# Fp16 halves in place of fp32 operands in an RWKV block's mixing products

### What is the reference?

```python
# x: (4, 1024, 128); all W: (128, 128)
xx = jnp.concatenate([jnp.zeros_like(x[:, :1]), x[:, :-1]], axis=1)
xk = x * time_mix_k + xx * (1.0 - time_mix_k)      # likewise xv, xr
k = jnp.einsum('btc,dc->btd', xk, W_key)           # likewise v, r
sr = jax.nn.sigmoid(r)
w = -jnp.exp(time_decay)
wkv = _wkv(w, time_first, k, v)                    # a scan over t
att = jnp.einsum('btc,dc->btd', sr * wkv, W_output)
x = _layernorm(x + att)
# then x = _layernorm(x + shared experts + routed experts (top 2 of 8))
```

### What does the change do?

x is split into an fp16 high half (ScalarE: x times 16, rounded) and an fp16 low half (VectorE: x times 16 minus the high half). The mixing weights are split the same way, once, with a scale of 64. Each fp32 matmul of the mixing products becomes three fp16 matmuls: high by high, low weights by high x, high weights by low x. In the output, x is added by two fp16 matmuls with a scaled identity in place of one fp32 matmul; the product with `gated` stays fp32. The scale of 1024 is taken out in the exponentials, in `neg_w`, `first_s` and `out_w`. The load of x now waits for the low half (`x_low`) of the chunk that used the buffer, and the high half of a chunk for the output product that used its `xs2` buffer.

```diff
 def load_chunk(c):
-                    sp.wait_ge(att_ready, c.n - 1)
+                    sp.wait_ge(x_low, c.n - 1)
...
 def mix_x(c, i, bank, ready):
-                nc.tensor.matmul(bank, att_w[:, i, 0, :], xt[c.par][:, 1:CH + 1], start=True, stop=False)
-                nc.tensor.matmul(bank, att_w[:, i, 1, :], xt[c.par][:, 0:CH], start=False, stop=True).then_inc(ready, 1)
+                for old in range(2):
+                    for k, (w, s) in enumerate(((0, 0), (1, 0), (0, 1))):
+                        mm = nc.tensor.matmul(bank, att_w[:, w, i, old, :], xs2[c.par][:, s, 1 - old:1 - old + CH],
+                                              start=(old == 0 and k == 0), stop=(old == 1 and k == 2))
+                mm.then_inc(ready, 1)
...
 def attend_out(c):
-                    nc.tensor.matmul(o, gated[:, t * P:(t + 1) * P], att_raw[:, 3, :], start=(t == 0), stop=False, skip_group_check=True)
-                    mm = nc.tensor.matmul(o, xt[c.par][:, 1 + t * P:1 + (t + 1) * P], ident, start=False, stop=True,
-                                          skip_group_check=True)
+                    nc.tensor.matmul(o, gated[:, t * P:(t + 1) * P], out_w[:, :], start=(t == 0), stop=False, skip_group_check=True)
+                    for s in range(2):
+                        mm = nc.tensor.matmul(o, xs2[c.par][:, s, 1 + t * P:1 + (t + 1) * P], ident_x[:, :], start=False,
+                                              stop=(s == 1), skip_group_check=True)
...
 def mix_k(c):
-                pe.wait_ge(xt_in[c.par], c.half * 16 + 16)
+                pe.wait_ge(x_low, c.n + 1)
...
 # ScalarE
+            def high_x(c):
+
+                act.wait_ge(xt_in[c.par], c.half * 16 + 16)
+                if not (isinstance(c.half, int) and c.half == 0):
+                    act.wait_ge(att_ready, c.n - 1)
+                nc.scalar.activation(xs2[c.par][:, 0, 0:CH + 1], xt[c.par][:, :], ACT.Copy, scale=SI).then_inc(x_high, 1)
...
 # ScalarE's step, behind the last GELUs of q
+                if k is not None:
+                    high_x(k)
                 if c is not None:
                     normalise(c)
...
 # ScalarE's start
             nc.scalar.activation(decay[:, :], vec[:, 0:1], ACT.Exp).then_inc(decay_done, 1)
+            high_x(Chunk(0, 0))
+            high_x(Chunk(0, 1))
             first_relus(0)
...
 # VectorE
+            def low_x(c):
+
+                dve.wait_ge(x_high, c.n + 1)
+                v.scalar_tensor_tensor(out=xs2[c.par][:, 1, 0:CH + 1], in0=xt[c.par][:, :], scalar=SI,
+                                       in1=xs2[c.par][:, 0, 0:CH + 1], op0=ALU.mult, op1=ALU.subtract).then_inc(x_low, 1)
...
 # VectorE's step
                 if q is not None:
                     gaps(q)
+                if k is not None:
+                    low_x(k)
                 if c is not None:
                     split_rows(c)
...
 # VectorE's start
+            def split_weights(lo, hi):
+                part = slice(lo, hi)
+                for i in range(lo, hi):
+                    counted(v.tensor_scalar(att_f[:, i, 0, :], att_raw[:, i, :], mix_s[:, i:i + 1], None, ALU.mult))
+                    counted(v.tensor_scalar(att_f[:, i, 1, :], att_raw[:, i, :], one_minus[:, i:i + 1], None, ALU.mult))
+                dve.wait_ge(prep, count[0])
+                counted(v.tensor_copy(att_w[:, 0, part, :, :], att_f[:, part, :, :]))
+                dve.wait_ge(prep, count[0])
+                counted(v.tensor_tensor(att_w[:, 1, part, :, :], att_f[:, part, :, :], att_w[:, 0, part, :, :], ALU.subtract))
+
+            split_weights(0, 1)
+            low_x(Chunk(0, 0))
+            split_weights(1, 3)
...
             scan_max(Chunk(0, 0))
+            low_x(Chunk(0, 1))
```

More of the change, by code:

```diff
@@ L43 @@
 SX = 64.0
+SI = 16.0
+SK = SW * SI
 SH = 16.0
@@ L101, in build @@
         att_raw = sb("att_raw", [P, 4, C])
+        mix_s = sb("mix_s", [P, 3])
         one_minus = sb("one_minus", [P, 3])
-        att_w = sb("att_w", [P, 3, 2, C])
+        first_s = sb("first_s", [P, 1])
+        att_f = sb("att_f", [P, 3, 2, C])
+        att_w = sb("att_w", [P, 2, 3, 2, C], F16)
+        out_w = sb("out_w", [P, C])
+        ident_x = sb("ident_x", [P, C], F16)
         decay = sb("decay", [P, 1])
@@ L115, in build @@
         xt = [sb(f"xt{i}", [P, CH + 1]) for i in range(2)]
+        xs2 = [sb(f"xs2_{i}", [P, 2, CH + 2], F16) for i in range(2)]
         state = [sb(f"state{i}", [P, 3, CH + 1]) for i in range(2)]
@@ L230, in build @@
         decay_done = sem("decay_done")
+        x_high = sem("x_high")
+        x_low = sem("x_low")
         prep = sem("prep")
@@ L510, in _ @@
             mix_k(Chunk(0, 1))
+            pe.wait_ge(prep, PREP_MIX + 4)
             step(Chunk(0, 0), None, Chunk(0, 1), Chunk(1, 0))
@@ L612, in exps_state @@
             def exps_state():
-                nc.scalar.activation(expd[:, :, 0, :], relu[:, :, 0, :], ACT.Exp, scale=-1.0).then_inc(exp_state, 1)
+                nc.scalar.activation(expd[:, :, 0, :], relu[:, :, 0, :], ACT.Exp, scale=-1.0 / SK).then_inc(exp_state, 1)
             def exps_out():
-                nc.scalar.activation(expd[:, :, 1, :], relu[:, :, 1, :], ACT.Exp, scale=-1.0).then_inc(exp_out, 1)
+                nc.scalar.activation(expd[:, :, 1, :], relu[:, :, 1, :], ACT.Exp, scale=-1.0 / SK).then_inc(exp_out, 1)
             def gates(c):
                 act.wait_ge(r_ready, c.n + 1)
-                nc.scalar.activation(exp_r[:, :], R, ACT.Exp, scale=-1.0).then_inc(gate_done, 1)
+                nc.scalar.activation(exp_r[:, :], R, ACT.Exp, scale=-1.0 / SK).then_inc(gate_done, 1)
             def high_weights(c):
@@ L654, in shared_gelu, with step @@
                 nc.scalar.activation(HID[f % 4], FCB[f % 2], ACT.Gelu, scale=1.0 / (SW * SX)).then_inc(hid_done, 1)
-            def step(c, q, n):
+            def step(c, q, n, k):
                 if q is not None:
@@ L693, in _ @@
             gates(Chunk(0, 0))
-            step(Chunk(0, 0), None, Chunk(0, 1))
-            step(Chunk(0, 1), Chunk(0, 0), Chunk(1, 0))
+            step(Chunk(0, 0), None, Chunk(0, 1), Chunk(1, 0))
+            step(Chunk(0, 1), Chunk(0, 0), Chunk(1, 0), Chunk(1, 1))
             with act.Fori(1, CHUNKS // 2 - 1) as h:
[L697 to L701, removed]
+                step(Chunk(h, 0), Chunk(h - 1, 1), Chunk(h, 1), Chunk(h + 1, 0))
+                step(Chunk(h, 1), Chunk(h, 0), Chunk(h + 1, 0), Chunk(h + 1, 1))
+            step(LAST0, Chunk(CHUNKS // 2 - 2, 1), LAST1, None)
+            step(LAST1, LAST0, None, None)
+            step(None, LAST1, None, None)
             act.wait_ge(gap_done, CHUNKS)
@@ L786, in scan_max @@
                                        op0=ALU.add, op1=ALU.subtract).then_inc(diff_done, 1)
-                v.scalar_tensor_tensor(out=diff[:, 1, :], in0=K, scalar=vec[:, 1:2], in1=S[:, 0, 0:CH],
+                v.scalar_tensor_tensor(out=diff[:, 1, :], in0=K, scalar=first_s[:, 0:1], in1=S[:, 0, 0:CH],
                                        op0=ALU.add, op1=ALU.subtract).then_inc(diff_done, 1)
@@ L1093, in _ @@
             dve.wait_ge(att_in, 32)
-            counted(v.tensor_scalar(one_minus[:, :], vec[:, 2:5], -1.0, 1.0, ALU.mult, ALU.add))
+            counted(v.tensor_scalar(one_minus[:, :], vec[:, 2:5], -SW, SW, ALU.mult, ALU.add))
+            counted(v.tensor_scalar(mix_s[:, :], vec[:, 2:5], SW, None, ALU.mult))
+            counted(v.tensor_scalar(first_s[:, :], vec[:, 1:2], SK, None, ALU.mult))
             dve.wait_ge(prep, count[0])
[L1096 to L1100, removed]
+            def split_weights(lo, hi):
[8 more added lines that the diff above has]
+            split_weights(0, 1)
+            assert count[0] == PREP_K
+            low_x(Chunk(0, 0))
+            split_weights(1, 3)
             assert count[0] == PREP_MIX
+            counted(v.tensor_scalar(out_w[:, :], att_raw[:, 3, :], 1.0 / SK, None, ALU.mult))
             dve.wait_ge(decay_done, 1)
-            counted(v.tensor_scalar(neg_w[:, :], decay[:, :], -1.0, None, ALU.mult))
+            counted(v.tensor_scalar(neg_w[:, :], decay[:, :], -SK, None, ALU.mult))
             dve.wait_ge(prep, count[0])
@@ L1107, in _ @@
             scan_max(Chunk(0, 0))
+            low_x(Chunk(0, 1))
             dve.wait_ge(consts_in, 48)
+            counted(v.tensor_scalar(ident_x[:, :], ident_h, 1.0 / SI, None, ALU.mult))
             dve.wait_ge(shared_in, 48)
@@ L1349, in _ @@
                 first_results(n)
-PREP_K, PREP_MIX, PREP_ALL = 7, 11, 18
+PREP_K, PREP_MIX, PREP_ALL = 11, 17, 26
 def kernel(**inputs):
```

### Where does the old version spend its time?

The page is one execution under the profiler, slowest core; times in us unless marked ns, Lnnn a source line. Parts: engine busy times, 40 slices in busy tenths (PEclk is TensorE's granted clock), DMA queues, the critical chain, the costliest instruction groups (busy, mean ns, idle before and its releaser), DMA issues.

```text
span 417.6 us, 9468 instructions
## 1 busy us (share of the span) xinstructions
PE 305.5 (73%) x2760; PEld 236.1 (57%) x2761; DVE 310.5 (74%) x860; ACT 226.6 (54%) x378; POOL 224.2 (54%) x266
## 2 busy tenths in 40 slices
PE   3646979799797997997768549998998989940000
PEld 1233665685655766574565439887997979830000
DVE  2897987969998888887775507676776767725995
ACT  1606628547485762859535337675675657630064
POOL 0220416636366471665846605677676887764820
PEclk9966969979999998999998959999999999985555
DMA  7202021031110302100001921322232232208323
GB/s 235 79 0 76 2 75 40 13 96 33 58 51 19 97 29 75 36 16 25 28 13 46 146 64 55 91 81 81 67 91 69 71 86 78 69 6 278 124 84 119
DMA packets 29530, 29.27 MB, mean 70 GB/s; under 512 B 4396, under 2 KB 25133, under 8 KB 29376
## 3 DMA queue, kind: packets, MB, share of 16 engines
q1 hardware_dynamic: 24960, 20.51, 17.9%
q0 software_dynamic: 4544, 8.44, 6.6%
HBM read 17.22 MB, written 12.62 MB: 71 GB/s over the span
## 4 chain that ended last, share of the span: by engine, by line
PE 38%; DVE 29%; POOL 11%; issue 10%; DMA 8%; ACT 2%; SPq 1%; POOLq 0%; DVEq 0%; ACTq 0%
PE ps L551 13%; PE ps L567 13%; POOL sorted_x L1276 8%; DVE inverse L833 5%; DMA sorted_x<-rows,slot 3%; PE ps L455 3%; DVE gated L839 3%; DVE relu L1162 3%; PE ps L529 2%; DMA xt<-in_xT 2%; DVE both L825 2%; DVE bst L1169 2%; PE ps L410 1%; PE ps L465 1%; PE ps L446 1%
## 5 line engine op out<-in xcount | busy, mean ns | idle before, releaser
L1314 POOL DMA_INDIRECT routed_y<-ys,unit_id x78 | 82.2, 1054 | 23.1 <-issue 22.0
L1276 POOL DMA_INDIRECT sorted_x<-rows,slot x64 | 67.6, 1057 | 18.9 <-issue 18.9
L455 PEld LDWEIGHTS ps<-sh_raw,hid 128*128 128x128 f32 x512 | 68.9, 201 | 13.9 <-ACT hid L654 4.6
L654 ACT ACTIVATE hid<-ps 128x512 f32<-128x512 f32 x64 | 37.4, 597 | 68.6 <-PE ps L446 68.5
L455 PE MATMUL ps<-sh_raw,hid 128*128 128x128 f32 x512 | 70.7, 286 | 2.4 <-ACT hid L654 2.4
L1142 DVE TENSOR_SCALAR hid_h<-hid 128x512 f16<-128x512 f32 x78 | 34.1, 437 | 45.3 <-ACT hid L719 45.3
L551 PE MATMUL ps<-x1t,rt_w 128*128 128x256 f16 x468 | 59.0, 277 | 1.7 <-issue 1.2
L567 PE MATMUL ps<-rt_w,hid_h 128*128 x624 | 57.4, 219 | 0.1
L1144 DVE SCALAR_TENSOR_TENSOR hid_l<-hid,hid_h 128x512 f16<-128x512 f32 x78 | 54.1, 694 | 2.7
L567 PE MATMUL ps<-rt_w,hid_l 128*128 x312 | 54.4, 219 | 0.0
L446 PE MATMUL ps<-x1t,sh_w 128*128 128x512 f16 x192 | 53.1, 394 | 0.0
(11 more groups left out here) (155 smaller groups left out, 550.7 us busy)
## 6 DMA issues: line engine op xcount, KB each, us to landing
xs<-sorted_x SPq DMA_DIRECT2D x39, 129.0 KB
stage<-in_w_rt SPq DMA_DIRECT2D x8, 512.0 KB, 4.6
rt_w<-routed_y SPq DMA_DIRECT2D x8, 512.0 KB, 7.5
xt<-in_xT SPq DMA_DIRECT2D x8, 256.5 KB, 3.7
out<-sh_raw SPq DMA_DIRECT2D x8, 256.0 KB, 2.3
routed_y<-ys,unit_id POOLq DMA_INDIRECT x78, 2.4
sorted_x<-pad SPq DMA_DIRECT2D x9, 129.0 KB, 4.8
sh_raw<-in_w_sh SPq DMA_DIRECT2D x1, 1024.0 KB, 7.0
```

Source lines behind the costliest of these rows:

```text
L455: mm = nc.tensor.matmul(Y[:, t * C:(t + 1) * C], HID[f % 4][:, t * P:(t + 1) * P], sh_raw[:, 1, f * P:(f + 1) * P], start=(f == 0 and t == ...
L654: nc.scalar.activation(HID[f % 4], FCB[f % 2], ACT.Gelu, scale=1.0 / (SW * SX)).then_inc(hid_done, 1)
L1276: g_.indirect_dma_start(sorted_x, bass.IndirectOffsetOnAxis(ap=slot[c.par][:, k, t:t + 1].bitcast(U32), axis=0), rows[src][:, t, :], None) ...
L1314: g_.indirect_dma_start(routed_y, bass.IndirectOffsetOnAxis(ap=unit_id[u.buf][:, k:k + 1].bitcast(U32), axis=0), ys[u.buf][:, k, :], None, ...
```

### How long did it take before?

| | before |
|---|---|
| time, median of 3 (lowest to highest) | 420.27 us (418.67 to 422.47) |
| span of the profiled execution | 417.6 us |
| TensorE matmul busy (PE) | 305.5 us, 73% |
| VectorE busy (DVE) | 310.5 us, 74% |
| ScalarE busy (ACT) | 226.6 us, 54% |
| GpSimd busy (POOL) | 224.2 us, 54% |
| fp32 mixing matmuls on x (L410), busy | 27.9 us, 48 records, mean 666 ns |
| granted TensorE clock, 31 to 68 us / 96 to 155 us | 0.81 / 1.00 |

### Faster or slower?

Run time went up by 0.84%.

The kernel with the change takes 421.25 us in the median of 20 runs, the kernel before 419.46 us in the 20 runs beside it. The ratio of the two is 1.0084 (95% interval 1.0057 to 1.0110): a small loss, some 3.5 us of 418, worked out from the ratio.

The account below looks back on a forecast made before the run. No engine was held to be the bound alone: a step of about 25 us goes round GpSimd's scatters and VectorE. TensorE's -1, ScalarE's +1.5 and the start's +0.5 sum to +1 us: 421 us, range 416 to 426 us.

Parts of the forecast that it names:

- the credit to TensorE: First three attention steps, where TensorE's products come last: fp16 products save 0.4 us each, -1 us together.
- The third chunk's K product: At the start: its low half comes behind the 1.22 us VectorE operation, product about 1.2 us shorter: +0.5 us.
- the start of the first chunk: First product starts some 1.3 us later and is as much shorter: 0.
- The split in the steps: ScalarE's copy pushes normalised rows back about 0.6 us: about 0.5 us in each of three early steps, +1.5 us; later absorbed.
- 0.86 us of slack: Later steps: `gated` waits 0.86 us for GpSimd's numerator, which was to take the 0.6 us delay of ScalarE's rows.
- the slower way: Slack used up, 0.6 us in all seven steps, lower clock more often: 427 us; slower by over 1%, chance 0.26.

### Why the time hardly moved, and where the prediction missed

The main cause: the change adds a split of x on ScalarE and VectorE, and a start that waits for it, and these cost more than its TensorE time brings. With all the added work kept but the products put back to fp32, the kernel took 1.0129 times the time of before (interval 1.0081 to 1.0178), 5.4 us more. The change whole took 1.0084 times (1.0057 to 1.0110), 3.5 us more. The fp16 products gave back the 1.9 us between them. That the added work costs time is clear of noise; the 1.9 us alone are not, but with the start mended the same comparison gives 1.7 us (1.0089 against 1.0048).

The traces tell where. Up to the second chunk's last `gated`, at about 57 us, a part mostly at the lower clock, fp16 was 1.5 us ahead of fp32, with the split in both, and 2.0 us with the start mended, counted from the landing of the first x. Behind that it brought next to nothing: between 55 and 160 us, a step without a half-clock stretch took 25.09 us on average in the kernel before, 25.53 us with the split and fp32 products, and 25.49 us with the change (three, four and eight such steps, from seven traces, with filled waits or the start mended among them). So each such step pays about 0.4 us for the split and gets back less than 0.1 us.

A part of the loss goes with TensorE's clock. With TensorE's waits for `gated` filled with unused matmuls in both kernels, the change was only 1.2 to 1.7 us behind instead of 3.5 us. That puts the clock's part at 1 to 2 us; it is a difference of differences, no closer than a microsecond, and the kernel before still had two half-clock stretches in its filled trace where the change had none. The two traces without filled waits fit the lower end: between 50 and 212 us both have 17 us at half the clock, and the change is still 2.5 us behind at the eighth chunk's last `gated`.

Point by point:

- The time: 421 us was forecast with a range of 416 to 426 us, and 421.25 us was measured. The change was forecast at +1 us; by the ratio it was +3.5 us, still within the 1% that was called no change. That the time came so near is luck in part: the kernel before was faster in the later runs (419.46 us) than in the three on which the forecast stood (420.27 us), and while three costs were put too low, the credit to TensorE was too low as well.
- TensorE: some 14 us less busy time was forecast, nearly all off the path. The trace has 305.5 us before and 294.2 us after, 11.3 us less. The path was credited with 0.4 us in each of the first three steps, some 1 us; the runs give 1.9 us. The credit was about half of that, and the gain came otherwise: 0.5 to 1.0 us up to the first chunk's last `gated`, 1.03 us in the first step, and nothing in the next one when it ran at full clock (25.62 us with the change, 25.55 us with the split and fp32 products).
- The third chunk's K product: forecast as +0.5 us, since its low half was put behind a 1.22 us VectorE operation. The trace has its scan 1.67 us late, of which 1.09 us were there before that step began; the rest, 0.6 us, is as forecast. It could have been spared: with the low half ahead of that operation the step was 1.13 us shorter, in both kernels in which this was tried.
- **The first step that failed: the start of the first chunk, forecast as 0.** Its product was held to start 1.3 us later and be as much shorter. It started 1.6 us later and was only 1.0 us shorter, so its scan was 0.57 us late. The other 0.5 us was overlooked: ScalarE runs in order and makes the second chunk's high half ahead of the first chunk's relus, and that half waited for x until 13.56 us. The first `gated` was 1.09 us late. Other traces of the same start differ, as the first x lands up to 1 us sooner or later: counted from the start of the first matmul in the kernel before (first x there) or of the first high half in those with the change, the last `gated` of the chunk comes after 21.5 us in both traces of the former and after 22.2 to 22.5 us in three of the latter. So the start costs 0.7 to 1.0 us. With x loaded sooner and the third chunk's low half ahead of the 1.22 us operation, the change took 1.0048 times the time of before instead of 1.0084, 1.5 us less; the same alterations took 1.7 us off the kernel with the products in fp32. In both pairs of traces 1.13 us of that come by the order of the low half. The lead of 1.55 us and 1.67 us after the first step stood nearly unchanged up to the seventh chunk: what is lost at the start isn't absorbed.
- **The split in the steps, a second miss: held to be absorbed in the later ones.** Forecast was +0.5 us in each of three early steps and nothing later, where 0.86 us of slack should take it. In traces where it has no half-clock stretch, the step from about 57 us takes 24.98 us in the kernel before (its waits filled), 25.55 us with the split and fp32 products: 0.57 us, as forecast, but with the change it takes 25.62 us, so that the 0.4 us credited to TensorE there are missing. A later one, at 110 us, took 25.08 us before and 25.46 us with the change (its waits filled), the next 25.21 us and 25.39 us: 0.2 to 0.4 us each where 0 was forecast.
- **The third step that failed: the clock was left out of the sum** and stood only in the sentence on the slower way. The mean granted clock fell from 0.899 to 0.891, and across 27 runs of the kernel before 0.01 of it goes with 1.9 us: about 1.5 us. That is an association and no proof. By filling the waits about 2 us of the loss went. In a kernel with the fp16 products and the change's start, but no split in the steps (it leaves x of the chunks from the third on unsplit, and so a part of the computation out), the clock was 0.878 and the time still 1.0077 times that of before. TensorE had the same matmuls to do there as with the change, so less work on it doesn't explain that lower clock; with its waits filled this kernel was not run. Where TensorE's products alone differed, with the start mended and the split in both, the clock was 0.900 with fp32 and 0.889 with fp16. The slower way as forecast, 427 us with the 0.6 us landing in all of seven steps, came about in part only: the split does cost in the later steps, and the clock did fall, by less.

The Trainium skill, page "TensorE: Matmul & The Clock Gate", section "HAM oscillation — how this bites in real kernels", describes a kernel whose waits between bursts of matmuls brought the lower clock back with each one, and advises to reorder the loop so that the array stays at the higher one. The runs agree in kind: with the waits filled, the kernel before went to 0.9906 of its time and the change to 0.9946. The same page's section "Back-to-back issue gap" gives N/2.4 + 2.5 ns at the higher clock for a matmul of N columns by itself, 216 ns for 512, and 131 ns for one in a stream. The trace of the kernel before has 0.65 us for three fp16 matmuls of 512 columns in a row, which agrees with the first figure and not with the second.

What stays open: why a half-clock stretch comes in one step and not in the next with like waits, why the kernel without the split in its steps has the lowest clock of all, and why GpSimd's numerator comes 1.4 us later in some steps than in others, as in that kernel's step from 105 to 131 us, which was 26.4 us long with next to no half-clock stretch. Nor is the last 1.5 us of the 4.0 us between the two profiled spans accounted for, which come behind the last `gated`.

### What carries over to other kernels?

A product made cheaper on an engine that waits anyway is paid for by those it waits for: price the preparation on their path first, and look for every in-order instruction behind the new one, at the start above all, where data is still on its way. Put the preparation that the next product waits for ahead of longer work that nobody waits for yet; here that order was worth 1.1 us. And when TensorE has waits in a loop, taking work off it can lower its granted clock: compare the mean clock of many runs, not two traces, and see whether unused matmuls in the waits bring the time down before counting busy time as a gain.

### What did the runs show of the hardware that was not expected?

Eleven unused fp16 matmuls of 128x384 in each step, put into waits of 1.2 to 1.8 us, made both kernels faster: the kernel before took 0.9906 (0.9872 to 0.9940) of its time, and the change went from 1.0084 to 0.9946 (0.9917 to 0.9976). Between 50 and 215 us, half-clock stretches of 3 to 7 us began in the second of a step's two waits for `gated` or within 0.7 us of its end; four fp32 matmuls of 128x128 took 2.02 us in them and 1.11 us outside. They fall in the same steps when only the start is altered, and in others when the products are; a step with one was 1.2 to 2.6 us longer than one without.
